# Feed-forward of a two-attention network: units dealt over weight tiles, tokens as rows of the down product

## The edit

The 16 experts' units are dealt so that every routed tile holds 8 units of each expert in the same order (22 routed tiles behind 3 shared ones, the third filled up with zeros). So one table, routing weight by unit row and token, serves all routed tiles: it is made once by repeating each weight 8 times and eight transposes, and VectorE multiplies silu by it; the selection matmul and its table are gone. The down product takes tokens as rows: h is the stationary operand, four blocks of 128 tokens, and 256 features are the columns. Weights are held in a ring of four tiles, their low parts are made by VectorE instead of GpSimd (`between`, for the tile two ahead), and PSUM banks of the gate and up products are doubled. The shared tiles run by token half, and so do the last four tiles, so that the first half of the tokens is finished four steps ahead of the second; its residual, norm and transposes, and the first pieces of the attention behind it, are moved ahead. The output is stored in four parts.

```diff
-NJ = (NE * I_E + I_S + P - 1) // P
-N_SHARED = I_S // P
+NJ = (I_S + P - 1) // P + NE * I_E // P
+N_SHARED = (I_S + P - 1) // P
+PER_TILE = P // NE
+RING = 4
+TAIL_TILE = 19
+LAST_TILES = 21
@@ VectorE, feed-forward
+                w_lo(0, 0, 0)
                 norm_lo(s)
-                v.memset(cwb[:, :, :], 0.0)
-                v.memset(cw[:, :, :], 1.0)
+                w_lo(1, 1, 1)
...
-                    link(v.tensor_tensor(cw[:, :, 0:NE], ex[:, :, :],
-                                         cinv[:, :].unsqueeze(2).broadcast_to([P, NT, NE]), ALU.mult))
-                def route_parts():
-                    for part in range(3):
...
+                    v.tensor_tensor(cwx[:, :, :, :], ex[:, :, :].unsqueeze(3).broadcast_to([P, NT, NE, PER_TILE]),
+                                    cinv[:, :].unsqueeze(2).unsqueeze(3).broadcast_to([P, NT, NE, PER_TILE]),
+                                    ALU.mult).then_inc(sem(f"{s}_cwx"), 1)
+                def step(k, half, b, routed, between=None):
+                    dve.wait_ge(sem(f"{s}_silu"), since(s, "silu") + k + 1)
+                    if routed:
+                        v.tensor_tensor(sg[:, b, :], sg[:, b, :], cwu[:, HALF * half:HALF * half + HALF],
+                                        ALU.mult).then_inc(sem(f"{s}_sgc"), 1)
+                        dve.wait_ge(sem(f"{s}_sgc"), since(s, "sgc") + k + 1 - HEAD_STEPS)
+                    dve.wait_ge(sem(f"{s}_u"), since(s, "u") + k + 1)
...
+                    v.tensor_tensor(hf[:, b, :], ps[:, 2 + b, :], sg[:, b, :], ALU.mult).then_inc(sem(f"{s}_h"), 1)
+                    if between is not None:
+                        between()
+                    dve.wait_ge(sem(f"{s}_h_hi"), since(s, "h_hi") + k + 1)
...
+                    v.tensor_tensor(h_lo[:, b, :], hf[:, b, :], h_hi[:, b, :].bitcast(F32),
+                                    ALU.subtract).then_inc(sem(f"{s}_h_lo"), 1)
@@ VectorE, in the tail: k is the step
+                        elif k == HALF_0_DONE:
+                            residual("f", 0)
+                            mean_square("b", "f", 0)
+                        elif k == HALF_0_DONE + 1:
+                            variance("b", 0)
+                        elif k == HALF_0_DONE + 2:
+                            normalized("b", 0)
@@ TensorE
-                    mm(ps[:, 2, :], sel[:, P * j:P * j + P] if isinstance(j, int) else sel[:, bass.ts(j, P)],
-                       cwt[:, at:at + HALF]).then_inc(sem(f"{s}_c"), 1)
-                    for c in range(NC):
-                        for n, (a, b) in enumerate(((0, 0), (0, 1), (1, 0))):
-                            ins = mm(ps[:, 4 + 2 * c + half, :],
-                                     (wf_hi, wf_lo)[a][:, u, 2 * D + P * c:2 * D + P * c + P],
-                                     (h_hi, h_lo)[b][:, half, :], first and n == 0, last and n == 2)
+                    for m in range(4):
+                        o = ps[:, 4 + 2 * half + m // 2, D * (m % 2):D * (m % 2) + D]
+                        for n, (a, w) in enumerate(((0, 0), (0, 1), (1, 0))):
+                            ins = t_.matmul(o, (h_hi, h_lo)[a][:, b, P * m:P * m + P],
+                                            (wf_hi, wf_lo)[w][:, slot, 2 * D:3 * D],
+                                            start=first and n == 0 and m % 2 == 0, stop=last and n == 2,
+                                            skip_group_check=True)
...
+                for t in range(NT):
+                    last = t_.transpose(ps[:, 2 * (t // 4), P * (t % 4):P * (t % 4) + P],
+                                        cwx[:, t, :, :].rearrange("p e i -> p (e i)"), idf[:, :])
...
-                turn_back(s)
+                if s == "f":
+                    norm("b", 0, 2, 4)
+                down(2 * NJ - 1, (NJ - 1) % RING, 1, 1, last=True)
...
+            first_proj(0)
+            first_proj(1)
+            values_b((0, 1, 2))
+            norm("b", 2, 2, 4)
+            values_b((3,))
+            pe.wait_ge(sem("b_xt_lo"), 4)
+            first_proj(2)
+            first_proj(3)
@@ order of the steps: (step, tile, token half)
+HEAD = [(half * N_SHARED + j, j, half) for half in range(2) for j in range(N_SHARED)]
+TAIL = [(2 * j + half, j, half) for j in range(TAIL_TILE, LAST_TILES) for half in range(2)]
+TAIL += [(2 * LAST_TILES + half * (NJ - LAST_TILES) + j - LAST_TILES, j, half)
+         for half in range(2) for j in range(LAST_TILES, NJ)]
@@ GpSimd
-            def ffn(s):
-                norm(s)
-                def tile(j, u, first):
-                    pool.wait_ge(sem(f"{s}_w_hi"), since(s, "w_hi") + j + 1)
-                    g_.tensor_tensor(wf_lo[:, u, :], wf[:, u, :], wf_hi[:, u, :].bitcast(F32),
-                                     ALU.subtract).then_inc(sem(f"{s}_w_lo"), 1)
@@ SyncE
-            sp.wait_ge(sem("g_added"), since("g", "added") + NT // 2)
-            sp.dma_start(out.rearrange("t p d -> p t d"), x[:, :, :]).then_inc(sem("stored"), 16)
+            for n in range(NT // 2):
+                sp.wait_ge(sem("g_added"), since("g", "added") + n + 1)
+                sp.dma_start(out[2 * n:2 * n + 2].rearrange("t p d -> p t d"),
+                             x[:, 2 * n:2 * n + 2, :]).then_inc(sem("stored"), 16)
```

More of the change, by code:

```diff
@@ L101, in build @@
         rb = sb("rb", [P, 2, HALF])
+        own = ExitStack()
+        with own:
+            wf_hi = sb("wf_hi", [P, RING, 3 * D], F32R, own)
+            wf_lo = sb("wf_lo", [P, RING, 3 * D], F32R, own)
+            wf = sb("wf", [P, 2, 3 * D], c=own)
+            sg = sb("sg", [P, 2, HALF], c=own)
+            hf = sb("hf", [P, 2, HALF], c=own)
+            h_hi = sb("h_hi", [P, 2, HALF], F32R, own)
+            h_lo = sb("h_lo", [P, 2, HALF], F32R, own)
+            cwu = sb("cwu", [P, T], c=own)
+            cwx = sb("cwx", [P, NT, NE, PER_TILE], c=own)
+            wg = sb("wg", [P, NC, NE], c=own)
+            wg_hi = sb("wg_hi", [P, NC, NE], F32R, own)
+            wg_lo = sb("wg_lo", [P, NC, NE], F32R, own)
+            lgs = sb("lgs", [NE, T], c=own)
+            lg = sb("lg", [P, NT, NE], c=own)
+            ex = sb("ex", [P, NT, NE], c=own)
+            top = sb("top", [P, NT, 8], c=own)
+            topi = sb("topi", [P, NT, 8], U32, own)
+            topf = sb("topf", [P, NT, 8], c=own)
+            iota = sb("iota", [P, NT * TOPK, NE], c=own)
+            hit = sb("hit", [P, NT * TOPK, NE], c=own)
+            chosen = sb("chosen", [P, NT, NE], c=own)
+            csum = sb("csum", [P, NT], c=own)
+            cinv = sb("cinv", [P, NT], c=own)
+        ot = sb("ot", [P, HA, T])
         own = ExitStack()
@@ L332, in _ @@
             load_group(1)
-            for piece in range(6):
-                swap(piece, piece % 2)
+            for n in range(6):
+                swap(n, n % 2)
             all_groups(sp, group)
@@ L353, in _, with variance @@
             v.memset(negh[:, :, :], -0.5).then_inc(sem("padded"), 1)
-            def norm(s, before):
+            def variance(s, half):
                 me = sem(f"{s}_ln")
[L359 to L386, removed]
@@ new lines, in variance @@
+                for t in range(4 * half, 4 * half + 4):
+                    dve.wait_ge(me, since(s, "ln") + 4 * half + t + 1)
+                    v.bn_aggr(mv[:, t, :], stats[:, t, :]).then_inc(me, 1)
+                dve.wait_ge(me, since(s, "ln") + 8 * half + 8)
+                four = slice(4 * half, 4 * half + 4)
+                ins = v.tensor_scalar(var[:, 0, four], mv[:, four, 1], LN_EPS, None, ALU.add)
+                if s == "a":
+                    ins.then_inc(sem("a_var_eps"), 1)
+                    dve.wait_ge(sem("a_var_eps"), half + 1)
+                    ins = v.scalar_tensor_tensor(out=var[:, 1, four], in0=var[:, 0, four], scalar=RMS_EPS,
+                                                 in1=mv[:, four, 1], op0=ALU.mult, op1=ALU.add)
@@ L387, in norm, with normalized @@
+                ins.then_inc(sem(f"{s}_var"), 1)
+            def normalized(s, half):
+                dve.wait_ge(sem(f"{s}_rstd"), since(s, "rstd") + half + 1)
+                for t in range(4 * half, 4 * half + 4):
                     v.tensor_scalar(z[:, t, :], x[:, t, :], mv[:, t, 0:1],
@@ L389, in norm, with norm_lo @@
                                     ALU.subtract, ALU.mult).then_inc(sem(f"{s}_z"), 1)
-            def norm_lo(s):
-                for q in range(2 * NC):
+            def norm(s, before):
+                for half in range(2):
+                    if before is not None:
+                        residual(before, half)
+                        mean_square(s, before, half)
+                    else:
+                        for t in range(4 * half, 4 * half + 4):
+                            dve.wait_ge(sem(f"x_loaded{t // 2}"), 16)
+                            v.bn_stats(stats[:, t, :], x[:, t, :]).then_inc(sem(f"{s}_ln"), 1)
+                    variance(s, half)
+                for half in range(2):
```

(157 more changed lines are left out.)

403 lines of the change are left out of this document (175 added, 228 removed).

## The program it belongs to

```python
def _mlp(x, wg, wu, wd):
    return silu(x @ wg.T) * (x @ wu.T) @ wd.T

def ffn(x):                                # x: 1024 x 256
    scores = softmax(x @ gate_w.T)         # 16 experts
    topk_w, topk_idx = top_k(scores, 4)
    topk_w = topk_w / sum(topk_w)
    cw = zeros((T, 16)).at[arange(T)[:, None], topk_idx].add(topk_w)
    y = sum(cw[:, e, None] * _mlp(x, w_gate[e], w_up[e], w_down[e]) for e in range(16))  # 176 units each
    return y + _mlp(x, sw_gate, sw_up, sw_down)                                          # 352 shared units
```

## Where the time went without the edit

| what | before |
| --- | --- |
| median of three runs | 1641.6 us |
| span of the profiled execution | 1645.3 us |
| TensorE matmuls, busy | 1479.0 us (90%) |
| TensorE weight loads, busy (beside the matmuls) | 1159.1 us (70%) |
| VectorE, busy | 1126.8 us (68%) |
| ScalarE, busy | 861.6 us (52%) |
| GpSimd, busy | 764.2 us (46%) |
| chain that ended last: TensorE / VectorE / issue / ScalarE | 59% / 20% / 12% / 5% |

### Its profile

The page is one execution under the profiler, slowest core; times in us unless marked ns, Lnnn a source line. Parts: engine busy times, 40 slices in busy tenths (PEclk is TensorE's granted clock), DMA queues, the critical chain, the costliest instruction groups (busy, mean ns, idle before and its releaser), DMA issues.

```text
span 1645.3 us, 26906 instructions
## 1 busy us (share of the span) xinstructions
PE 1479.0 (90%) x7804; PEld 1159.1 (70%) x7804; DVE 1126.8 (68%) x2042; ACT 861.6 (52%) x1899; POOL 764.2 (46%) x622
## 2 busy tenths in 40 slices
PE   6999999998899999779889888888898987899997
PEld 4888888866577777557777776676677765677775
DVE  5666666535455555569999998999999845455554
ACT  2444444443333333367778777787877743333332
POOL 3455555433111211277768686777776442121120
PEclk9999999999899999789999999999999998899999
DMA  3010000002111110210101010101100012111111
GB/s 103 25 34 24 24 23 12 8 28 66 30 48 38 38 48 19 80 37 17 36 15 40 19 34 21 31 24 26 27 20 20 2 38 72 29 38 48 38 38 35
DMA packets 30362, 55.68 MB, mean 34 GB/s; under 512 B 6256, under 2 KB 13744, under 8 KB 30000
## 3 DMA queue, kind: packets, MB, share of 16 engines
q1 hardware_dynamic: 30256, 54.42, 11.4%
HBM read 40.76 MB, written 1.05 MB: 25 GB/s over the span
## 4 chain that ended last, share of the span: by engine, by line
PE 59%; DVE 20%; issue 12%; ACT 5%; POOL 2%; DVEq 1%; ACTq 0%; POOLq 0%
PE ps L1122 52%; DVE h_lo L602 5%; PE ps L1425 5%; DVE nmb L652 2%; DVE pt_lo L667 2%; ACT h_hi L984 2%; DVE qh L644 2%; DVE qh L642 2%; PE ps L1222 1%; ACT pt_hi L1044 1%; DVE rb L429 1%; POOL wo_lo L774 1%; ACT pb_low L1034 1%; DVE ot L675 1%; DVE ra L629 1%
## 5 line engine op out<-in xcount | busy, mean ns | idle before, releaser
L786 POOL TENSOR_TENSOR wf_lo<-wf,wf_hi 128x768 fp32r<-128x768 f32 x50 | 92.4, 1847 | 393.2 <-ACT wf_hi L958 393.2
L667 DVE TENSOR_TENSOR pt_lo<-ps,pt_hi 128x512 fp32r<-128x512 f32 (+3 forms) x384 | 206.8, 550 | 36.0 <-ACT pt_hi L1044 34.3
L1122 PE MATMUL ps<-kh,qh 128*128 128x512 f32 (+3 forms) x768 | 197.2, 366 | 16.6 <-DVE qh L644 8.3
L602 DVE TENSOR_TENSOR h_lo<-hf,h_hi 128x512 fp32r<-128x512 f32 x100 | 123.2, 1232 | 124.0 <-ACT h_hi L984 123.9
L1044 ACT CAST pt_hi<-ps 128x512 fp32r<-128x512 f32 (+3 forms) x384 | 176.0, 480 | 59.7 <-PE ps L1425 53.2
L652 DVE TENSOR_REDUCE nmb<-ps 128x1 f32<-128x1024 f32 (+7 forms) x256 | 191.0, 747 | 16.7 <-PE ps L1122 15.1
L1122 PEld LDWEIGHTS ps<-kh,qh 128*128 128x128 f32 x768 | 137.8, 195 | 45.8 <-ACT pb_low L1034 8.4
L1122 PE MATMUL ps<-xt_hi,wf_hi 128*128 128x512 f32 x400 | 160.2, 401 | 5.0 <-DVE cwt L608 4.7
L1122 PE MATMUL ps<-pt_hi,vst 128*128 128x512 f32 (+3 forms) x384 | 163.5, 426 | 0.0
L1122 PE MATMUL ps<-xt_lo,wf_hi 128*128 128x512 f32 x400 | 158.9, 397 | 0.0
L1122 PE MATMUL ps<-xt_hi,wf_lo 128*128 128x512 f32 x400 | 158.6, 397 | 0.0
(11 more groups left out here) (180 smaller groups left out, 4022.0 us busy)
## 6 DMA issues: line engine op xcount, KB each, us to landing
wf<-in_wf SPq DMA_DIRECT2D x50, 384.0 KB, 3.0
rb<-raw SPq DMA_DIRECT2D x192, 64.0 KB, 2.0
wa<-in_wa SPq DMA_DIRECT2D x16, 384.0 KB, 3.0
wb<-in_wb SPq DMA_DIRECT2D x8, 384.0 KB, 3.0
wo<-in_wo_a SPq DMA_DIRECT2D x16, 128.0 KB, 2.0
wo<-in_wo_b SPq DMA_DIRECT2D x16, 128.0 KB, 2.0
sel<-in_sel SPq DMA_DIRECT2D x2, 800.0 KB, 4.3
lb<-in_lb SPq DMA_DIRECT2D x16, 72.0 KB, 2.9
```

What stands on the lines that cost most here:

```text
L602: v.tensor_tensor(h_lo[:, b, :], hf[:, b, :], h_hi[:, b, :].bitcast(F32), ALU.subtract).then_inc(sem(f"{s}_h_lo"), 1)
L667: v.tensor_tensor(pt_lo[:, s % 3, at], ps[:, 4 + s % 2, at], pt_hi[:, s % 3, at].bitcast(F32), ALU.subtract).then_inc(sem("b_pt_lo"), 1)
L786: g_.tensor_tensor(wf_lo[:, u, :], wf[:, u, :], wf_hi[:, u, :].bitcast(F32), ALU.subtract).then_inc(sem(f"{s}_w_lo"), 1)
L1122: return t_.matmul(o, l, r, start=start, stop=stop)
```

## Forecast, written ahead of the run

TensorE was taken to bound the feed-forward loops. Loop 46, routing chain 4, handover 12 and end 6, less 3 for VectorE work, gave 65 us saved: 1576 us, range 1555 to 1600.

## Measured

The edit saved 4.5% of the run time.

The kernel after takes 1569.84 us (median of four runs, 1567.17 to 1572.58) against 1643.12 us for the kernel before beside it: a ratio of 0.9547, 95% interval 0.9529 to 0.9566, so some 73 us less. The profiled execution's span is 1565.3 us.

A forecast was written before the change was run, and what follows sets the result against it.

The forecast's parts named there:

- The loop: Feed-forward loops: a tile falls from 9.47 to about 8.45 us, so 46 routed tiles save some 46 us.
- the new down product: Feed-forward tiles: twelve matmuls of 256 columns cost 1.43 us against 1.41 for six of 512, so nothing extra.
- The routing matmuls: Feed-forward tiles: dropping both matmuls that spread the routing weights saves 0.47 us a tile.
- The split: Feed-forward tiles: making the weights' low parts on VectorE, not GpSimd, shortens the 1.93 us low part of h again.
- The forecast's way to a slower kernel: Loops: 50 VectorE weight splits, each 1.93 us and fully waited for, return 96 us: about 1672 us; chance of slower 0.03.
- The heads and ends of the loops: Around the loops: perhaps 4 us saved on routing waits, 3 us lost to added VectorE work.
- the routing chain: Ahead of each loop: no three-part split and four more steps of cover save perhaps 4 of 5.6 us waited.
- added VectorE work: Norm beside the tail's products, and first weight tile's split ahead of the input's low parts: 3 us lost.
- The handover: First feed-forward to next attention projections: 21 us between them, 12 us saved with half the tokens done early.
- The end: Kernel end, 1634.2 to 1645.3 us: no turning back and half the output stored early save 6 us.

## Afterwards

### Why the prediction was right

The measured outcome, 0.9547 of the time before, comes for the most part from the feed-forward loops: a tile went from 9.47 to 8.48 us because TensorE issues no routing matmuls any more and no longer waits for a low part of h that GpSimd's weight split stretched to 1.9 us. Put into the old kernel alone, these two edits brought 57 of the 73 us: 1589.68 us against 1646.83, with a tile at 8.39 us, so that 50 of the 57 lie in the loop.

- The forecast of 1576 us was 6 us above the 1569.84 us measured, and inside its range of 1555 to 1600.
- The loop. Forecast: 8.45 us a tile, 46 us in all. Measured: 8.48 us, 0.99 us less than before, or 45.5 us over 46 tiles. The price of the new down product was right too: twelve matmuls of 256 columns take 1.44 us, six of 512 took 1.40. Over 50 steps that is 2 us a layer and not quite the forecast's "nothing".
- The two parts of the loop's gain do not add as they were written down. The routing matmuls were priced at 0.47 us a tile; taken out alone they gave 0.21 us a tile and 11 us in all, since in one half of each tile TensorE waits for the low part of h and the missing matmul only lengthens the wait (0.39 to 0.60 us). With the wait gone as well, the second matmul counts, and the tile falls to 8.39 us.
- The split. Forecast: leaving GpSimd makes the low part short again. It does (0.69 us), but in the new order the loop did not need it, which the forecast did not see: with the splits put back on GpSimd the step stays at 4.24 us and the kernel took 1574.04 us (0.9588, interval 0.9553 to 0.9623). The new order alone takes the collision off the path: the split meets only the end of the low part (0.94 us), and TensorE needs the result 2.5 us after the low part starts, not 1.4 us. So, other than the forecast has it, the loop's sum did not hang on the move of the split.
- The forecast's way to a slower kernel, that VectorE's splits take 1.93 us each and are waited for (1672 us), did not come true here: the split costs 0.95 us, and lies where VectorE would wait for ScalarE. That it can come true was seen: put behind the second low part of each tile of the old kernel, it made TensorE wait 2.44 us a tile, and the kernel took 1787.04 us.
- The heads and ends of the loops were the mis-sized term: forecast +4 for the routing chain and -3 for added VectorE work, measured 12.5 us (58.0 us gained in the two loops, less 45.5 for the tiles). The 5.6 us of waiting for the routing parts went whole, as did 4.7 us for the copied table, which the sum left out, and the moved splits cost TensorE a wait of 0.9 us once in each layer; the rest of this term was not taken apart. Ahead of the loops 4.4 us were gained where a loss was feared: in each layer eight norm operations take 2.83 us instead of 4.35 and 4.32 us, because no split runs beside them (with the splits back on GpSimd they took 4.20 and 4.17 us). That is 3.0 of the 4.4 us; the rest was not taken apart.
- The handover: forecast 12 us, measured 11.3. With the first half's norm moved behind the last product the stage took 40.5 us instead of 32.4, so the early half is 8.1 of it, some 3.3 of these because TensorE no longer does the next projections at the 1.2 GHz level; the rest was not taken apart. The forecast counted the stage from 661.7 us, but that is the end of a piece of the chain: the last down product ended at 664.7 us, so 18.1 and not 21 us lay ahead of the projections at 682.79, and that 12 came so close is partly luck. The whole time of that run (0.9569) is not clear of the kernel after's by its interval.
- The end: forecast 6 us, measured 4.0. The same misreading: 1634.2 us was taken for the end of the last matmul, but the last down product ended at 1637.15 us, so the old end was 8.15 us and not 11.1.

The Trainium skill, "SBUF — State Buffer", section "Who interferes with whom", says that a VectorE instruction with two inputs in SBUF contends with a GpSimd instruction that reads SBUF, that the shared ports are an exclusive lock, and that the order of issue decides who blocks. The trace agrees: in the kernel before, the low part of h started 0.47 us into a split of 1.85 us and ended 0.54 us behind the split's end. The page also says that a VectorE instruction with at most one input in SBUF, outside its two-port modes, does not contend; the product that makes h, which reads one input from PSUM, kept its 0.69 us beside a split (at 532.49 us) in the run with the splits back on GpSimd.

### What to carry to other kernels

Two losses in one loop need not add: where an engine waits once per iteration for a chain that starts at its own earlier work, matmuls removed ahead of the wait can merely lengthen it, so find the iteration's last wait first. An operation that takes far more than its usual time beside one of another engine (here 1.92 us for 0.69) may be in a collision; either move one of them to another engine or shift the order so that there is more cover, and give a moved operation a place where its new engine would have waited anyhow, looking at what needs its result next. Work that can be finished for one half of the data shortens a handover even where the loop itself gains nothing.

### What the runs showed of the hardware

- A wait of 2.44 us in each tile mostly cost more than itself. In the run with the split on VectorE behind the second low part of each tile about two tiles of three took 13.07 us and had TensorE's matmuls of 512 columns 0.43 us apart, the 1.2 GHz level, for some 3 us from about 1 us behind the wait, with a granted clock of 0.87 over the tile. The third tile took 11.52 us, at 1.00 throughout (windows of one tile of each kind):

```profile
572.45:585.50 13.05, 10.64 (x37) 7.75 (x38) 5.02 (x7) 3.17 (x5) 0.00 (x0) 0.87 0.09 30
1527.45:1538.96 11.51, 9.07 (x37) 6.71 (x39) 5.02 (x7) 3.17 (x5) 0.00 (x0) 1.00 0.12 34
```

- Changing the weights with every matmul of 256 columns costs little: loads of 0.19 us each run beside matmuls that start 0.12 us apart, and twelve such matmuls take 1.44 us where six of 512 columns took 1.40. The Trainium skill, "TensorE: Matmul & The Clock Gate", section "Back-to-back issue gap", gives N / 2.4 GHz + 2.5 ns for a single matmul at full clock, which is 109 and 216 ns for 256 and 512 columns, and measured about 131 ns at 512 columns in a stream. The trace does not agree with either: it has 120 and 233 ns, the latter in streams as well.
